# A recommender kernel: extra rows of R read by group, and other slots for spreading the embeddings

**Profiler page.** One profiled execution on the slowest core, in us unless ns is written; L12 is line 12 of the kernel. 1 busy time (PEld: TensorE's weight loads), 2 busy tenths in 40 slices (PEclk: granted clock), 3 DMA queues, 4 the chain that ended last, 5 costly groups with the idle time before them and its releaser, 6 DMA issues.

```text
span 500.9 us, 6738 instructions
## 1 busy us (share of the span) xinstructions
PE 452.5 (90%) x2429; PEld 391.5 (78%) x2429; DVE 386.0 (77%) x441; ACT 247.6 (49%) x360; POOL 245.8 (49%) x213
## 2 busy tenths in 40 slices
PE   2998998897599979999699968999999988999996
PEld 2997876785588858888588857888898867889985
DVE  5368899993668987888678977888888968867781
ACT  1247657652634446545634436445646473534450
POOL 5777878887777878785077702786000000000000
PEclk9999999999699998999899998999999998999998
DMA  8963541545645555455545544555555453433400
GB/s 312 391 220 84 171 128 17 144 111 162 162 126 140 146 146 160 124 155 145 158 125 147 139 128 147 138 145 163 155 157 156 138 160 116 134 118 116 143 1 0
DMA packets 43062, 71.76 MB, mean 143 GB/s; under 512 B 8364, under 2 KB 12076, under 8 KB 43029
## 3 DMA queue, kind: packets, MB, share of 16 engines
q1 hardware_dynamic: 36373, 69.51, 43.1%
q0 software_dynamic: 6656, 1.82, 5.4%
HBM read 66.34 MB, written 4.96 MB: 142 GB/s over the span
## 4 chain that ended last, share of the span: by engine, by line
PE 55%; DVE 17%; ACT 10%; issue 10%; DMA 5%; SPq 3%; DVEq 0%; ACTq 0%
DVE Qb L875 9%; PE psO L503 5%; PE psO L506 5%; PE psA L467 5%; PE psA L468 5%; PE psB L472 5%; PE psB L469 5%; PE psA L477 5%; PE psB L478 5%; PE psO L505 4%; ACT QHb L654 4%; DMA R<-XD 3%; PE psX L442 2%; DVE QLb L885 2%; PE psA L411 2%
## 5 line engine op out<-in xcount | busy, mean ns | idle before, releaser
L389 POOL DMA_INDIRECT E<-in_table,idx x208 | 245.5, 1180 | 102.2 <-issue 62.4
L654 ACT CAST QHb<-Qb 127x1024 fp32r<-127x1024 f32 (+1 forms) x95 | 99.8, 1050 | 201.9 <-DVE Qb L875 200.7
L875 DVE TENSOR_TENSOR Qb<-R,S 127x1024 f32<-127x1024 f32 (+1 forms) x93 | 113.6, 1221 | 37.6 <-PE psB L478 17.8
L885 DVE TENSOR_TENSOR QLb<-Qb,QHb 127x1024 fp32r<-127x1024 f32 (+1 forms) x95 | 116.2, 1231 | 25.4 <-ACT QHb L654 25.0
L467 PE MATMUL psA<-QHb,AH 127*128 127x512 f32 (+1 forms) x192 | 76.8, 400 | 4.4 <-ACT QHb L654 3.5
L477 PE MATMUL psA<-QLb,AH 127*128 127x512 f32 (+1 forms) x192 | 75.6, 394 | 0.1
L468 PE MATMUL psA<-QHb,AL 127*128 127x512 f32 (+1 forms) x192 | 75.4, 393 | 0.0
L472 PE MATMUL psB<-QHb,BL 127*128 127x512 f32 (+1 forms) x192 | 75.2, 392 | 0.0
L478 PE MATMUL psB<-QLb,BH 127*128 127x512 f32 (+1 forms) x192 | 75.2, 392 | 0.0
L469 PE MATMUL psB<-QHb,BH 127*128 127x512 f32 (+1 forms) x192 | 75.1, 391 | 0.0
L467 PEld LDWEIGHTS psA<-QHb,AH 127*128 127x128 f32 (+1 forms) x192 | 36.4, 190 | 13.4 <-ACT QHb L654 3.4
(11 more groups left out here) (164 smaller groups left out, 749.5 us busy)
## 6 DMA issues: line engine op xcount, KB each, us to landing
R<-XD SPq DMA_DIRECT2D x93, 234.0 KB
S<-XD SPq DMA_DIRECT2D x62, 234.0 KB
TRS<-XD SPq DMA_DIRECT2D x78, 80.0 KB
XD<-X SPq DMA_DIRECT2D x31, 156.0 KB
TQ<-XD SPq DMA_DIRECT2D x26, 156.0 KB
E<-in_table,idx POOLq DMA_INDIRECT x208
w1raw<-in_w1c SPq DMA_DIRECT2D x3, 832.0 KB, 11.4
d1raw<-in_W SPq DMA_DIRECT2D x1, 2048.0 KB, 19.2
```

The costliest lines, as they stand in the source:

```text
L389: pool.indirect_dma_start(E[p][:, ND + f, :], None, table, bass.IndirectOffsetOnAxis(ap=idx[:, t, f:f + 1], axis=0), element_offset=f * V ...
L654: copy(grouped(c, g, QHb, QHs)[p, :, :], grouped(c, g, Qb, Qs)[p, :, :]).then_inc(qh_done, 1)
L875: last = tt(Qb[g][p, :, :], R[p, g:g + 1, :].broadcast_to([p.stop, 2, CW]), S[c % 2][p, :, :], ALU.mult)
L885: last = tt(grouped(c, g, QLb, QLs)[p, :, :], grouped(c, g, Qb, Qs)[p, :, :], grouped(c, g, QHb, QHs)[p, :, :].bitcast(fp32), ALU.subtract)
```

**Starting point.**

| | before |
|---|---|
| median of 3 runs | 502.21 us (501.52 to 502.81) |
| profiled execution, its own time | 502.69 us |
| span of the profile | 500.9 us |
| PE busy | 452.5 us (90%) |
| DVE busy | 386.0 us (77%) |
| ACT busy | 247.6 us (49%) |
| POOL busy | 245.8 us (49%) |
| the chain that ended last | PE 55%, DVE 17%, ACT 10%, issue 10%, DMA 5%, SPq 3% |

**Reference program.**

```python
x_embeds = emb_W[fld, discrete_x]                                   # 1024 x 26 x 16
linear_logits = dense_x @ dense_W + dense_b + lin_emb[fld, discrete_x].sum(axis=1)
h = concatenate([x_embeds.reshape(B, -1), dense_x], axis=1)
h = relu(bn(h @ W1 + b1)); h = relu(bn(h @ W2 + b2)); h = relu(bn(h @ W3 + b3))
dnn_logits = h @ Wout + bout
x0 = concatenate([x_embeds, dense_x[:, :, None] * dense_proj], axis=1)   # 1024 x 39 x 16
xj = x0
for W in (cin_W0, cin_W1, cin_W2):
    xj = einsum('bcd,bnd,fcn->bfd', xj, x0, W)
    p_list.append(xj.sum(axis=-1))
cin_logits = concatenate(p_list, axis=1) @ cin_out_W + cin_out_b
return linear_logits + dnn_logits + cin_logits
```

**Change tried.** The extra rows of R were read in one transfer for all three groups, behind the last group, with a semaphore of its own, and the first product of a chunk waited for it. Now each group's ten rows are read right behind that group's other rows, on the group's semaphore. The spread of a tile is told by two tables, SPREAD (first quarter of EX, and ED) and REST (the other three quarters). Tiles 4 to 7 move from slot (4t - 3, 3) to (4t - 4, 3), with the rest at (4t - 3, 0); tile 2 from (5, 3) to (5, 6) and (6, 0); tile 3 from (9, 3) to (9, 0). x of chunk 6 is turned at (4, 0) for (4, 1), that of chunk 8 at (6, 1) for (5, 5). The sum of the linear part of a tile stands one chunk later.

```diff
@@ def slots():
-    late = {2: (0, 2), 3: (1, 0), 4: (3, 3), 5: (3, 6), 6: (4, 1)}
+    late = {2: (0, 2), 3: (1, 0), 4: (3, 3), 5: (3, 6), 6: (4, 0), 8: (6, 1)}
     for n in range(2, NC):
         jobs[late.get(n, (n - LEAD, 5))].append(("xt", n))
...
-SPREAD = {(3, 0) if t == 1 else (4 * t - 3, 3): t for t in range(1, NT)}
+SPREAD = {{1: (3, 0), 2: (5, 6), 3: (9, 0)}.get(t, (4 * t - 4, 3)): t for t in range(1, NT)}
+REST = {{1: (3, 5), 2: (6, 0), 3: (9, 0)}.get(t, (4 * t - 3, 0)): t for t in range(1, NT)}
...
@@ SyncE, factors(n)
                 if n - 2 >= SWITCH:
-                    sp.wait_ge(rx_in, 16 * shared(n - 2))
                     sp.wait_ge(tb_in, 32 * shared(n - 2))
...
                     else:
                         sp.dma_start(R[0:KR, g, :], rows_from(x, RPT + 2 * RPT * g, 1)).then_inc(r_in[g], 16)
-                if n >= SWITCH:
-                    sp.dma_start(R[KR:KM, :, :], bass.AP(x, 0, [[2 * CW, XE], [CW, NB], [1, CW]])).then_inc(rx_in, 16)
+                        if n >= SWITCH:
+                            sp.dma_start(R[KR:KM, g, :], x[g:g + 2 * XE:2, :]).then_inc(r_in[g], 16)
...
@@ ScalarE, the slots
                     if (n, k) in SPREAD:
                         spread_x(SPREAD[n, k], 0, DG)
                         spread_dnn(SPREAD[n, k])
-                        if n != JOIN:
-                            spread_x(SPREAD[n, k], DG, D - DG)
+                    if (n, k) in REST and n != JOIN:
+                        spread_x(REST[n, k], DG, D - DG)
...
-                    if n == JOIN and k == 5:
-                        spread_x(1, DG, D - DG)
+                    if (n, k) in REST and n == JOIN:
+                        spread_x(REST[n, k], DG, D - DG)
...
@@ VectorE
             def multiply(n, c, g):
                 if g == 0:
                     dve.wait_ge(s_in[n % 2], s_loads(n))
-                    if n >= SWITCH:
-                        dve.wait_ge(rx_in, 16 * shared(n))
...
-                    dve.wait_ge(r_in[g], 16 * n)
+                    dve.wait_ge(r_in[g], 16 * (n + shared(n)))
...
-                if k == 5 and n % NG == 1 and NG < n < NC - NG:
+                if k == 5 and n % NG == 2 and NG < n < NC - NG:
                     linear_sum(n // NG + 1)
```

More of the change, by code:

```diff
@@ L211, in build @@
         s_in = [sem(f"s_in{p}") for p in range(2)]
-        rx_in = sem("rx_in")
         tb_in = sem("tb_in")
```

**Effect.** Faster: a run takes 6.1% less time than it did.

The changed kernel takes 471.49 us as the median of 4 runs (470.79 to 472.35), against 502.21 us before: a ratio of 0.9389, with a 95% interval of 0.9369 to 0.941. The forecast was 481 us, between 473 and 491. The direction and the two waits behind it were right; two terms of the sum were mis-sized. The gain is 30.7 us where 21 were expected, and the time lies 1.5 us under the range.

A forecast was written before the change was run, and what follows sets the result against it. It took TensorE as the bound behind the set-up, losing time to waits for the spread. 26.1 us off, 4 off for the clock and 8 to 9 given back made about 21 us less: 481 us, between 473 and 491.

The forecast's parts named there:

- the two waits behind it: TensorE's waits for ScalarE's spread of tiles 2 to 7, and VectorE's wait at chunk starts for the late rows of R.
- two terms of the sum: Granted clock regained as gaps shrink, 3 to 5 us off; new, smaller waits, 6 to 10 us given back.
- The waits for the spread of tiles 2 to 7, 26.1 us, should go: TensorE's waits for ScalarE's spread at tiles 2 to 7 should go, as spread or turn moves: 26.1 us off.
- A second wait feeds them, and without the early rows chunk 6 would still hold TensorE: VectorE stood 6.86 us at 124.30 for the last-issued rows; chunk 6's first rounding came behind that product.
- Three to five us back from the clock, 4 in the sum: Stretches with a gap ran at clocks of 0.82 and 0.94; 3 to 5 us return as gaps shrink.
- Six to ten us of new, smaller waits, 8 to 9 in the sum: New, smaller waits from SyncE's added issues, chunk 8's x and a busy VectorE: 6 to 10 us given back.
- the three reasons given: Two more SyncE issues per chunk, a tight arrival of chunk 8's x, and VectorE having to keep about 85% busy.
- The sum: 26.1 us off, 4 off for the clock, 8 to 9 given back: about 21 us less, 481 us.
- The side of slower: R and S late in most chunks, TensorE waiting about 1.2 us in 25 chunks: 505 us; slower had chance 0.03.

**Why the prediction was right in direction and short in size.**

**The main cause.** TensorE sets the time, and before the change two things in one chain held it. The first is the place of the spread of a fresh tile: only two slots ahead of the turn that needs it, and behind a rounding of ScalarE. The second feeds the first: that rounding waits for VectorE's first product of a chunk, and this one waited for a read that SyncE issued last. The chain at chunk 6 before the change, with 6.86 us of idle VectorE at its start and 9.41 us of idle TensorE at its end (L370 is the late read, L875 the product, L654 the rounding, L627 the spread, L442 the turn):

```profile
120.64 0.51 SPq L370 DMA_DIRECT2D R<-XD  x1
...
124.30 1.23 DVE L875 TENSOR_TENSOR Qb<-R,S 127x1024 f32<-127x1024 f32 x1 [6.86 <-DMA R<-XD]
...
125.55 1.05 ACT L654 CAST QHb<-Qb 127x1024 fp32r<-127x1024 f32 x1 [9.56 <-DVE Qb L875]
...
130.02 0.81 ACT L627 COPY EX<-E 128x156 f32<-128x156 f32 x2
...
130.88 1.08 PE L442 MATMUL psX<-ident,EX 128*78 128x128 f32 x4 [9.41 <-ACT EX L627]
```

With the reads by group alone the time fell by 1.7% (ratio 0.9826), with the new slots alone by 1.6% (0.9845), and with both by 6.1% (0.9389), where the first two multiply to 0.967. The two single changes were measured on another chip, where the kernel before took 499.4 us; their intervals, about 0.006 to either side, are far narrower than that distance. Each part uncovers what the other hides. With the slots alone the wait for the spread fell from 27.8 to 7.6 us, but VectorE stood 26.7 us for rows of R, more than the 18.9 us before, and 11.7 us of TensorE's gain came back as other waits.

**The waits for the spread of tiles 2 to 7, 26.1 us, should go.** Right: 27.8 us became 1.7 us, all of it tile 1's. On the chip where the kernel before took 499.4 us, the changed kernel with only tiles 4 to 7 in their old slots had 7.8 us of these waits back and took 482.2 us; with only tiles 2 and 3 and the turns of chunks 6 and 8 in their old slots it had 8.3 us back and took 479.1 us.

**A second wait feeds them, and without the early rows chunk 6 would still hold TensorE.** Right: with the new slots alone VectorE stood 7.0 us at chunk 6, and TensorE there 1.1 us for the rounding and 4.1 us for the spread. I valued the slots without the rows at 476 to 481 us before that run, and it took 492.7 us. What failed there was the view that late starts of VectorE reach TensorE only a few times: TensorE also stood 2.7 us for the low parts of products and 6.6 us at the DNN's input (none and 1.9 us before), and at chunk 8, whose x is turned later, VectorE stood 5.6 us.

**Three to five us back from the clock, 4 in the sum.** This term was too small. TensorE's busy time for the same products fell by 7.4 us, 452.5 to 445.1, and the mean granted clock rose from 0.971 to 0.993. I had valued it as if it shrank with the length of the gaps. In these kernels it went with their number. With the rows by group alone the waits for the spread, tile 1's left out, went from 26.1 to 13.4 us, but four of the five gaps over 2 us were still there, and the engine stayed busy for 454.6 us at a mean clock of 0.971. In 28 us windows from 61 to 453 us, five ran below a clock of 1.00 before (0.82 once, 0.94 four times) and the same five in that kernel (0.88 twice, 0.94 three times), which is the same loss in sum; in the changed kernel it is one (0.94, behind the wait of 2.4 us at 192.73). Two windows of the kernel with the rows alone, the first with a gap of 3.85 us and the second with one of 4.19 us:

```profile
117.00:145.00 28.00, 24.15 (x123) 21.04 (x122) 18.07 (x18) 13.21 (x19) 22.46 (x19) 0.88 0.63 169
...
229.00:257.00 28.00, 23.81 (x120) 20.63 (x120) 19.40 (x20) 12.89 (x19) 18.44 (x16) 0.88 0.48 130
```

The Trainium skill, in "TensorE: Matmul & The Clock Gate", section "HAM oscillation — how this bites in real kernels", describes a kernel that pays the fall of the clock at every wait for data instead of once. The trace agrees, with clocks of 0.88 in both windows here and 1.00 in the window of 201 to 229 us that has no gap. How much one gap costs is not fixed by its length: before the change the same window of 229 to 257 us had a gap of 4.20 us and a clock of 0.94.

**Six to ten us of new, smaller waits, 8 to 9 in the sum.** This step failed most. TensorE's idle time fell from 48.4 to 24.9 us, 23.5 against the 26.1 that went, so only 2.6 us came back: 2.4 us for a bank of psO at 192.73, and 0.2 net in all others. The wait for the bank comes with the new slots of tiles 2 and 3 and chunks 6 and 8: it stood in every kernel that had them (2.4 or 2.5 us) and in none that did not. None of the three reasons given brought such waits. VectorE does keep 86% busy from 117 to 453 us (287.9 of 336), and 26.01 of 28 us in one window, and TensorE does not stand there. VectorE's first product of chunk 8 started 1.7 us late, at 143.89, and TensorE did not stand for it. And for all of SyncE's two more issues of 0.51 us per chunk, VectorE's products waited for R only at two places from chunk 6 on. New waits of the size that was feared, 11.7 us, came in the kernel with all new slots and the late rows.

**The sum.** Span 500.9 to 470.0 is 30.9 us: 23.5 of idle time and 7.4 of busy time. The forecast's terms, 26.1 and 4 off and 8 to 9 given back, come to between 21 and 22; the clock brought 3.4 more and the new waits took about 6 less.

**The side of slower**, 505 us through late R and S in most chunks, did not come: VectorE's standing at products that need rows of R, from chunk 6 on, fell from 18.9 us (12.1, and 6.8 for which the trace shows no releaser) to two places, 1.74 and 0.24 us.

The Trainium skill, in "DMA: Bandwidth & Descriptors", section "Rules for kernel authors", advises to issue a transfer early and to wait on its semaphore late, and in the same table to make one large transfer of many small ones. The first is what the rows by group do, and the trace agrees: asked for at 113.70, used at 117.22. On the second the measurement decides here: three reads of 20 KB take about 1 us more of SyncE's queue per chunk than one of 60 KB (three issues of 0.51 us for one), and with all slots new they made the kernel 4.6% faster (ratio 0.9845 to 0.9389).

**What to carry to other kernels.**

When two waits stand in one chain, the worth of removing either alone is no estimate of removing both: here 1.7% and 1.6% became 6.1%. Count the gaps of TensorE that a change removes as well as their length, since here the clock came back only where a gap went away. A transfer whose parts are used at different times is better read by those parts, if the queue that issues it has idle time.

**What was not expected of the hardware.**

The time of one and the same program varies together with the clock. The changed kernel with tiles 2 and 3 and chunks 6 and 8 in their old slots ran in 473.3 us at a mean granted clock of 0.995 in one execution, and in 478.5 to 480.1 us at 0.984 or 0.985 in the other three. The difference of 5 to 7 us is near the 1% of clock, and larger than several of the terms argued about above. Only one of the slower executions has a trace, so whether TensorE's gaps differed as well is not shown.
